# Score rows, tile-wise rank scatters, own buffers for row 0, and the last heads' projection apart

## The edit

The scores of a row are transposed on VectorE (in blocks of 32) and stored as 16 rows of 128; in rows after the first this happens right after the last tile's normalisation, and only the broadcast load stands near the ranking. Each tile's rank is completed by an instruction of its own and scattered at once. The multiplication that gives the normed rows comes one step later than the router's dot product. Row 0's normed rows have sixteen buffers in place of three slots, and the first four query, key and value weights come straight into their slots by a converting transfer of GpSimd's queue. The first gathers and some output projections are interleaved, the feed-forward starts one or two steps earlier. In the last row, tiles 8 to 15 are projected without the last pair of heads as soon as the other pairs are stored; the last pair is transposed from its staging tile on the chip, projected by itself and added to the output apart.

```diff
-        self.after = out_projection(R - 1, range(12, 16))
+        self.after = [("p7", R - 1, 3)]
...
+            stream += out_projection(r, [12, 13, 14, 15, 8, 9, 10, 11])
+            stream += out_projection(r, range(8))
+            stream += [("p7", r, 2)] + [("o7", r, mt, n) for mt in range(8, 12) for n in range(2)]
...
-            put(sp, k0 - 3, "scst", r)
-            put(sp, k0 - 2, "scld", r)
+                put(vec, a + 3, "turn", r + 1)
+                put(sp, a + 4, "scst", r + 1)
...
+            put(sp, k0 - (2 if r == 0 else 4), "scld", r)
             for t in range(16):
                 put(vec, self.rank_step(r, t), "rank", r, t)
+                put(pool, self.rank_step(r, t), "comb", r, t)
             k1 = self.rank_step(r, 15)
-            put(vec, k1 + 1, "place", r)
-            put(pool, k1 + 1, "comb", r)
-            put(sp, k1 + 4, "combld", r)
+            put(sp, k1 + 2, "combld", r)
             put(vec, k1 + 5, "index", r)
...
-                eng.dma_start(out=scd[0].rearrange("(t p) -> p t", p=128), in_=sc[:, r % 2, :], allow_slow_non_contiguous=True).then_inc(*SCST.up(r, 16))
+                eng.dma_start(out=scd[0].rearrange("(t p) -> t p", p=128), in_=s16[r % 2 * ST:(r % 2 + 1) * ST, :]).then_inc(*SCST.up(r, 16))
...
-        for n in range(WQSLOTS):
-            load_wq(n)
...
-            eng.dma_start(out=xnd[0][t * 128:(t + 1) * 128, :], in_=tok[:, t % TOKSLOTS, :]).then_inc(*XN0[t % TOKSLOTS].up(t, 16))
+            eng.dma_start(out=xnd[0][t * 128:(t + 1) * 128, :], in_=xn0[:, t, :]).then_inc(*XN0.up("all", 16))
...
-                for k in range(ST):
-                    eng.indirect_dma_start(out=combd, out_offset=IOA(rk_u[:, k:k + 1], 0), in_=comb_sb[:, k, :], in_offset=None).then_inc(*COMBW.up(r, 16))
+                eng.indirect_dma_start(out=combd, out_offset=IOA(rk_u[:, k:k + 1], 0), in_=comb_sb[:, k, :], in_offset=None).then_inc(*COMBW.up(r, 16))
...
-        for n in range(3):
-            convert(("wq", n), wqkvd[n], wqkv_h[n])
+        for n in range(WQSLOTS):
+            eng.dma_start(out=wq_sb[:, n].rearrange("p k m -> p (k m)"), in_=wqkv_h[n]).then_inc(*WQ0[n].up(n, 16))
...
+            elif kind == "p7":
...
+                for q in range(8):
+                    mm = eng.transpose(tb[:, q, :], ostg[:, b % 2, q % 4, :], id_sb[:, :])
+            elif kind == "o7":
...
+                mm = eng.matmul(bank[:, :], oT[:, mt // 4 % 2, mt % 4, :], wo_sb[:, DT - 1, n * 512:(n + 1) * 512], start=True, stop=True)
...
+        for q in range(4):
+            for n in range(2):
...
+                mm = eng.matmul(end_bank(q)[n], oT[:, 1, q, :], wo_sb[:, DT - 1, n * 512:(n + 1) * 512], start=True, stop=True)
+            mm.then_inc(*END.up(q))
...
+        def turn_scores(r):
...
+            for b in range(4):
+                v(eng.transpose(s16[:, 32 * b:32 * b + 32], sc[32 * b:32 * b + 32, :, :].rearrange("p a t -> p (a t)")), ("turned", r))
...
+            v(eng.scalar_tensor_tensor(rk_u[:, c], rka[:, c], rkb[:, c], rkc[:, c], ALU.add, ALU.add), ("rank", r, t))
```

More of the change, by code:

```diff
@@ L80, in out_projection, with feed_forward @@
     return units
-def feed_forward(r):
-    units = [("gt", r, m) for m in range(4)]
+def feed_forward(r, ahead):
+    head = ahead[-4:]
+    units = ahead[:-4]
+    for m in range(4):
+        units += head[m:m + 1] + [("gt", r, m)]
     for ch in range(2):
@@ L88, in feed_forward @@
         if ch == 0:
-            units += [("gt", r, m) for m in range(4, 8)]
-        units += [("f2", r, ch, s, i) for s in range(8) for i in range(4)]
+            units += [("gt", r, m) for m in range(4, 7)]
+        for s in range(8):
+            units += [("f2", r, ch, s, i) for i in range(4)]
+            if ch == 0 and s == 0:
+                units.append(("gt", r, 7))
     return units
@@ L113, in first_ffn @@
     def first_ffn(self, r):
[L114 removed]
+        return r * ROWSTEPS + (36 if r == 0 else 44)
     def ready(self, unit):
@@ L119, in ready @@
         if kind in ("ot", "o"):
-            c = unit[2] // 4
-            return r * ROWSTEPS + 224 + 8 * (c + 1) + 3
+            return self.rows_stored(r, unit[2]) + 3
+        if kind == "p7":
+            return r * ROWSTEPS + 224 + 8 * (unit[2] + 1) + 1
         if kind == "gt":
@@ L128, in ready, with rows_stored @@
         return 0
+    def rows_stored(self, r, mt):
+        if r == self.R - 1 and mt >= 8:
+            return r * ROWSTEPS + 192 + 8 * (mt // 4 + 1)
+        return r * ROWSTEPS + 224 + 8 * (mt // 4 + 1)
     def place_row(self, r):
@@ L162, in place_row @@
                 cost = COST[queue[0][0]]
-                if cost > 0 and credit < cost / 2 and not (queue is part and l % 32 >= 28):
+                if cost > 0 and credit < cost / 2 and not (queue is part and l % 32 >= 28) and l < ROWSTEPS - 1:
                     break
@@ L233, in loads @@
                 put(sp, step[self.wq_units(n - 6)], "bv", n // 3)
-        for g in range(0, N, STEPS):
+        for g in range(0, N - 2 * STEPS, STEPS):
             put(sp, g + STEPS, "ostage", g // STEPS)
@@ L240, in loads @@
                 put(pool, step[("o", r, mt, 1)] + 1, "oadd", r, mt)
+                if r == R - 1 and 8 <= mt < 12:
+                    put(pool, step[("o7", r, mt, 1)] + 1, "oadd7", r, mt)
             if r + 1 < R:
@@ L273, in loads @@
         put(act, 9, "gate", 0)
+        put(vec, 8, "turn", 0)
+        put(sp, 9, "scst", 0)
         for k in range(16):
@@ L278, in loads @@
             put(pool, step[self.wq_units(n - WQSLOTS)] - 10, "cvwq", n)
+        for n in range(4):
+            put(pool, 140 + 4 * n, "cvwq", n)
         for s8 in range(8):
@@ L281, in loads @@
         put(pool, 150, "cvwo", 0)
-        rank = {"pow": 0, "gather": 1, "scatter": 2, "oadd": 2, "comb": 3, "cvw1": 4, "cvwq": 4, "cvw2": 4, "cvwo": 4, "base": 5,
+        rank = {"pow": 0, "gather": 1, "scatter": 1, "oadd": 2, "oadd7": 3, "comb": 3, "cvw1": 4, "cvwq": 4, "cvw2": 4, "cvwo": 4, "base": 5,
                 "tok": 0, "w1": 1, "w2": 1, "wq": 1, "bv": 1, "wo": 1, "bo": 1, "x": 2, "ostage": 3, "scst": 2, "scld": 2, "combld": 2, "xnst": 4, "basest": 4}
@@ L402, in _write_program @@
     ostg = sb("ostg", [128, 2, 4, 128], BF16)
+    with nc.sbuf_tensor("xn0", [128, ST, D], BF16) as xn0:
+        pass
     w1_sb = sb("w1_sb", [128, W1SLOTS, DT, 128], BF16)
     wo_sb = w1_sb[:, :, :, :].rearrange("p k a b -> p k (a b)")
+    gy, gs = sb("gy", [128, RING, 512]), sb("gs", [128, RING, 512])
     xst = sb("xst", [128, 2, D])
+    with nc.sbuf_tensor("s16", [2 * ST, 128], F32) as s16:
+        pass
     xnb = sb("xnb", [128, 2, D], BF16)
@@ L440, in stored_base @@
     def stored_base(r, t):
-        return BASE0.at("all") if r == 0 else BASEST[t % 2].at((r, t))
+        return BASE0[t // 8].at("all") if r == 0 else BASEST[t % 2].at((r, t))
     def wq_index(r, p, w):
         return (r * PAIRS + p) * 3 + w
-    conversions = [("wq", n) for n in range(6)]
+    conversions = [("wq", n) for n in range(4, 6)]
     for tasks in plan.pool:
@@ L452, in converted, with end_bank, end_tile, weights_there @@
         return CONV[conversions.index((kind, n)) % 2].at((kind, n))
+    def end_bank(q):
+        if q < 2:
+            return [ps_s[q][:, 0:512], ps_s[q][:, 512:1024]]
+        if q == 2:
+            return [ps_v[:, 0, :], ps_v[:, 1, :]]
+        return [ps_f[(len(plan.turns) + n) % 2][:, :] for n in range(2)]
+    def end_tile(q):
+        return (gy, gs)[q % 2][:, q // 2 * 2:q // 2 * 2 + 2, :].rearrange("p a c -> p (a c)")
+    def weights_there(w):
+        return WQ0[w].at(w) if w < WQSLOTS else WQL[w % WQSLOTS].at(w)
     def emptied(turn):
@@ L491, in task @@
                     eng.wait_ge(*FILL.at(plan.f1_unit(i - W1SLOTS)))
-                if i % 64 < W1SLOTS and i >= 64:
+                if i < W1SLOTS:
+                    eng.wait_ge(*XN0.at("all"))
+                elif i % 64 < W1SLOTS:
                     eng.wait_ge(*FILL.at(("o", i // 64 - 1, 15, 1)))
@@ L500, in task @@
                 else:
-                    eng.wait_ge(*BASE0.at("all"))
+                    eng.wait_ge(*BASE0[1].at("all"))
                 eng.wait_ge(*converted("w2", i % 8))
@@ L535, in task @@
                 if r == 0:
-                    eng.dma_start(out=out_hbm[r, k * 128:(k + 1) * 128, :], in_=x0[:, k, :]).then_inc(*BASE0.up("all", 16))
+                    eng.dma_start(out=out_hbm[r, k * 128:(k + 1) * 128, :], in_=x0[:, k, :]).then_inc(*BASE0[k // 8].up("all", 16))
                 else:
@@ L557, in task @@
                 if r == 0:
-                    eng.wait_ge(*BASE0.at("all"))
+                    eng.wait_ge(*BASE0[0].at("all"))
                 else:
@@ L594, in sync_program @@
             eng.wait_ge(*sem.at((R - 1, 1)))
-        for mt in (ST - 2, ST - 1):
+        for mt in (6, 7):
             eng.wait_ge(*OADD[mt % 2].at((R - 1, mt)))
-        eng.wait_ge(*BASE0.at("all"))
+        eng.wait_ge(*OADD7.at("all"))
```

(103 more changed lines are left out.)

90 lines of the change are left out of this document (44 added, 46 removed).

## What the kernel has to compute

```python
xn = layernorm(x)
out = x + attention(xn) + ffn(xn)
# attention: q, k, v, softmax(q k^T / 8) v, @ wo.T + bo
# ffn (mixture of depths), k = S // 2 = 1024 tokens of each row:
scores = einsum('bsd,d->bs', xn, w_router)
top_scores, top_idx = top_k(scores, k)
h = gelu(xn[top_idx] @ W1 + b1)
update = sigmoid(top_scores) * (h @ W2 + b2)
ffn = xn with update added at top_idx
```

## Where the time went without the edit

| | |
|---|---|
| median of 3 runs | 3679.64 us (3672.62 to 3702.8) |
| profiled execution | 3682.37 us, span 3680.7 us on the slowest core |
| spans of the eight cores | 3629.5 to 3680.7 us |
| granted TensorE clock | 0.942 to 0.949 of full speed |
| TensorE matmul busy | 3094.2 us, 84% |
| ScalarE busy | 2266.1 us, 62% |
| VectorE busy | 1758.0 us, 48% |
| GpSimd busy | 363.8 us, 10% |

### Its profile

How to read it: one execution, slowest core, us unless ns; L and a number is a source line. 1 busy time by engine, 2 the same in 40 slices (tenths; PEclk the granted TensorE clock), 3 DMA queues, 4 the chain that set the end, 5 groups by cost and what they waited for, 6 DMA issues and landing times.

```text
span 3680.7 us, 96799 instructions; the slowest of 8 cores (3629.5 to 3680.7 us)
## 1 busy us (share of the span) xinstructions
PE 3094.2 (84%) x38822; PEld 1980.1 (54%) x39168; DVE 1758.0 (48%) x3375; ACT 2266.1 (62%) x2597; POOL 363.8 (10%) x373
## 2 busy tenths in 40 slices
PE   2636789999967899999978788999896799999986
PEld 1413457557634556755744445765673455765753
DVE  5663552662246574365227466357225546136112
ACT  2435756786644686687545477678664478678652
POOL 1303010100012100010000310010001210000011
PEclk9868999999988999999988999999998899999988
DMA  6756754722374533342364443342327342242245
GB/s 169 158 98 130 167 135 126 157 82 94 95 107 95 139 116 100 112 128 87 94 105 100 93 141 106 111 137 84 108 78 107 76 112 74 74 104 57 79 93 95
DMA packets 213689, 397.67 MB, mean 108 GB/s; under 512 B 99792, under 2 KB 104016, under 8 KB 203088
## 3 DMA queue, kind: packets, MB, share of 16 engines
q1 hardware_dynamic: 193088, 307.49, 27.4%
q0 software_dynamic: 20176, 83.97, 15.9%
HBM read 299.01 MB, written 142.70 MB: 120 GB/s over the span
## 4 chain that ended last, share of the span: by engine, by line
PE 64%; DVE 17%; DMA 10%; issue 4%; ACT 2%; POOL 2%; SPq 1%; DVEq 0%; POOLq 0%; ACTq 0%
PE ps_f L737 13%; PE ps_s L749 11%; PE ps_v L765 10%; PE ps_f L698 10%; PE ps_f L730 9%; PE ps_f L708 5%; PE ps_f L723 4%; DMA scd<-sc 3%; DVE xnb L871 2%; DVE junk L890 2%; POOL combd L656 2%; ACT attn L787 2%; DMA xst<-x 2%; DVE junk L889 1%; DVE gs L923 1%
## 5 line engine op out<-in xcount | busy, mean ns | idle before, releaser
L787 ACT ACTIVATE attn<-ps_s 128x1024 bf16<-128x1024 f32 x2048 | 1982.2, 1023 | 1255.8 <-PE ps_s L749 1251.4
L765 PE MATMUL ps_v<-v_sb,attn 128*128 128x65 bf16 x16384 | 682.0, 195 | 143.1 <-DVE ostg L996 135.4
L765 PEld LDWEIGHTS ps_v<-v_sb,attn 128*128 128x128 bf16 x16384 | 630.6, 98 | 307.4 <-issue 185.6
L749 PE MATMUL ps_s<-q_sb,k_sb 64*128 64x512 bf16 x4096 | 641.2, 388 | 44.5 <-ACT attn L787 44.1
L698 PE MATMUL ps_f<-xn_T,wq_sb 128*128 128x512 bf16 x1899 | 468.2, 389 | 73.5 <-DVE q_sb L954 21.9
L737 PEld LDWEIGHTS ps_f<-w_sb,h_sb 128*128 128x128 bf16 x8192 | 462.4, 98 | 107.7 <-issue 107.0
L737 PE MATMUL ps_f<-w_sb,h_sb 128*128 128x128 bf16 x8192 | 504.8, 220 | 5.1 <-DVE h_sb L918 3.9
L730 PE MATMUL ps_f<-xng_T,w_sb 128*128 128x512 bf16 x1919 | 464.1, 385 | 48.3 <-issue 15.7
L698 PEld LDWEIGHTS ps_f<-xn_T,wq_sb 128*128 128x128 bf16 x2048 | 183.9, 99 | 347.9 <-issue 174.8
L730 PEld LDWEIGHTS ps_f<-xng_T,w_sb 128*128 128x128 bf16 x2048 | 182.7, 98 | 317.5 <-issue 137.2
L723 PE MATMUL ps_f<-w_sb,oT 128*128 128x512 bf16 x956 | 248.5, 405 | 93.9 <-DVE oT L971 69.3
(11 more groups left out here) (65 smaller groups left out, 1746.8 us busy)
## 6 DMA issues: line engine op xcount, KB each, us to landing
w_sb<-w1d SPq DMA_DIRECT2D x256, 256.0 KB, 3.1
w_sb<-w2d SPq DMA_DIRECT2D x64, 1024.0 KB, 5.1
out<-ost POOLq DMA_DIRECT2D x64, 512.0 KB, 5.7
wq_sb<-wqkvd SPq DMA_DIRECT2D x96, 256.0 KB, 3.0
xst<-x SPq DMA_DIRECT2D x48, 512.0 KB, 5.6
out<-xst SPq DMA_DIRECT2D x48, 512.0 KB, 3.7
od<-ostg SPq DMA_DIRECT2D x128, 128.0 KB, 3.6
tok<-od SPq DMA_DIRECT2D x64, 256.0 KB, 3.3
```

What stands on the lines that cost most here:

```text
L749: mm = eng.matmul(ps_s[i][:, par * 512:(par + 1) * 512], k_sb[64 * par:64 * par + 64, p % 2, kt * 128:(kt + 1) * 128], q_sb[64 * par:64 * ...
L765: mm = eng.matmul(ps_v[:, par, q * 65:(q + 1) * 65], attn[:, g % 2, i, par, q * 128:(q + 1) * 128], v_sb[:, p % 2, kt, par, 0:65], start=( ...
L787: eng.activation(attn[:, g % 2, i].rearrange("p a q -> p (a q)"), ps_s[i][:, :], AF.Exp, scale=0.125)._wait_ge(*SCORE.at((g, i))).then_inc ...
```

## Expected

TensorE, busy 84% of the span, was taken to bound the kernel; 110 (ranking) + 15 (clock) + 20 (start) + 35 (end) = 180 us saved, giving 3500 us, between 3430 and 3575.

## Measured

The edit saved 5.4% of the run time.

The changed kernel takes 3485.89 us (median of 4 runs, the lowest 3479.64) against 3682.26 us before: ratio 0.9456, 95% interval 0.9425 to 0.9488, so about 196 us less.

The account below looks back on a forecast made before the run.

Parts of the forecast that it names:

- VectorE standing for the scores: Around each row's ranking: VectorE's 94.4 us of waits on the broadcast score load mostly go, through earlier issue and 512-byte runs.
- The rank scatters: Around each row's ranking: scatters no longer queue behind the last rank, cutting VectorE's 81.4 us of index read-back waits.
- What VectorE and TensorE get back: At the ranking: VectorE loses some 130 of 176 us standing; TensorE regains 110 us, plus about 15 from its clock.
- The start: At the start: ScalarE's 23.1 us wait for a normed-row store behind weight conversions shrinks, saving about 20 us.
- The end: At the kernel's end: finishing with one pair of heads, with early work filling gaps, saves 35 us.
- Finishing after the last normalisation: At the end: work after the last normalisation takes about 15 us instead of some 40.
- early work fills the gaps: At the end: early work fills the gaps, part of the 35 us saved there; no size of its own.
- The way to a slower kernel: Scatters and reordered feed-forward delay gathers over 15 us per row, first and last stage give nothing: about 3730 us, chance 0.02.

## Looking back

### Why the prediction was right, and where it was not

The forecast was 3500 us by a gain of 180; the kernel took 3485.89 us (3483.32 by the runs that are compared here) against 3682.26, 196 less. The main cause is the ranking of the router's scores: it no longer stops the engines. On the mean of the cores the four rows, up to the last pair of heads, became 144 us shorter of 190 (41, 44, 38 and 21). With the score store, the burst of rank scatters and row 0's start put back, the kernel took 3651.90 us, 169 more than 3483.32, so these parts carry about four fifths of the gain. What was left of it lay nearly all in the last pair of heads and the end.

**VectorE standing for the scores: right.** The forecast took the 94.4 us that VectorE waited for the broadcast scores as time that TensorE would for the most part get back. With the store put back, late and in 4-byte pieces, the wait was 92.8 us again and the kernel took 3575.02 us, 92 more. The reason given, earlier issue and longer runs, is two things: with the runs short but the issue early the kernel took 3522.49 us, 39 more, of which row 0 had 28. In row 0, where the store cannot be early, the store took 27.95 us in 4-byte pieces and 9.98 in rows of 512 bytes. The Trainium skill, "DMA: Bandwidth & Descriptors", section Specifications, gives 512 bytes as the least transfer for the full rate; that fits these two times, though no run here tried a size between, nor parts the size of the pieces from their number.

**The rank scatters: the size was low and the mechanism half wrong.** The forecast said that VectorE stands 81.4 us for the index read-back, and that the scatters standing in a queue behind the last rank cost time only through that wait. With the sixteen scatters again in one burst the kernel took 3563.89 and 3574.35 us, 81 to 91 more. On cores 0 to 3 the cost is the wait for the read-back, 74 to 81 us before the change. On cores 4 to 7 that wait was 9 to 32 us, and the burst itself holds up TensorE, VectorE and ScalarE: before, the waits of VectorE and ScalarE that end by nothing named sum to 118 to 148 us a core, and after the change to nothing on these cores. With the index read five steps later and a burst, cores 4 to 7 still lost 93.5 us against the same kernel with the scatters spread, and cores 0 to 3 lost 33, of which 23.5 in row 0. The forecast read the waits of the slowest core alone, which was core 2, and so could not see this. That the total came out was in part luck: spreading the scatters takes away both costs, and only one was in the sum.

**What VectorE and TensorE get back: slightly low.** Of VectorE's 176 us of standing some 130 were to go; on the slowest core 165 went. TensorE's share was sized at 110 us plus 15 for the clock; the four rows gave 144. The granted clock rose from about 0.946 to 0.965; what that alone is worth was not measured.

**The start: right in kind, a third too large.** Twenty us were forecast for the store in SyncE's queue behind the weight conversions; the first exponential came 13.4 us earlier (108.7 against 122.1 us), and 12.9 later again with row 0's start put back. ScalarE's wait of 23.1 us for the store is gone, but its waits for VectorE's row scales grew from 31.0 us to 40.4, so 13.7 are left of it.

**The end: the size fits, the reason does not, and that is luck.** The forecast gave 35 us to projecting the last pair of heads apart, and the stages of the last pair and the end did shrink by 33. But with the old projection put back the kernel took 3481.63 us, as fast as the changed one. Two steps were off. Finishing after the last normalisation, forecast at about 15 us, took 25.0 (40.8 before). And "early work fills the gaps" failed: in row 3 up to its last pair TensorE stood idle 19.6 us with the new projection and 18.8 with the old (core 5), so the work put there filled nothing; it cost 16.3 us on the mean of the cores, against 15.1 gained behind it. Some 18 us of the last two stages stayed gained with the old projection (174.5 before, 156.6 with it). In that run the stores of the attention output to memory landed in 2.0 to 2.3 us instead of 4.4 to 7.2 (on four of the cores), and TensorE's waits for the tiles that come back fell from 26.0 us to 14.3, which is most of it. Why the stores land sooner was not settled, nor which part of the change brings it.

The way to a slower kernel, that scatters among the adds to the output delay the gathers, did not occur: with the index and the gathers even five steps later the kernel took 3486.36 us, so there was slack. Its price of about 3730 us does not follow from the forecast's own sum either: 15 us in each of four rows are 60, less than the 125 that the sum counted as gained around the ranking.

### What to carry to other kernels

A wait in an engine that works in program order costs the time of all that it feeds, so first look for what stands behind the wait and move the transfer ahead of it; making it shorter as well was worth 28 us here in the row where it could not be moved, and 2 to 5 in each of the others. Spread small scatters between other work rather than issue them in a burst, and read the waits of cores on both dies: the same burst cost one die a named wait and the other an unnamed one. Before taking work out of the tail, see whether the stage that is to hold it has idle time on the engine that bounds it and whether the work falls into it; here the idle time stayed as it was, and the tail's gain was paid back ahead of it.

### What the hardware showed that was not expected

Sixteen indirect scatters of 8 bytes a partition, issued by GpSimd back to back 1.24 us apart, stopped the other engines of cores 4 to 7 for up to 23.5 us at a time, with the data transfers at 1 GB/s in the middle of one burst; on cores 0 to 3 waits of that kind sum to at most 30.3 us in any run with the burst and mostly to nothing. Spread over 59 us in row 0 and some 100 us in the others, the same scatters left waits of that kind of at most 3.1 us a core. What it is that stalls, and why one die, was not tried. Small writes far from any wait have a trace of it: with the scores stored early in 4-byte pieces, waits of that kind sum to 8 to 54 us a core. With the same pieces stored late, where VectorE waits for them by name, they are at most 9.1.
